# A graph network kernel: pair search moved into the first message pass, scatters into the feed-forward stages, two buffers for the relational rows

**Profiler page.** How to read it: one execution, slowest core, us unless ns; L and a number is a source line. 1 busy time by engine, 2 the same in 40 slices (tenths; PEclk the granted TensorE clock), 3 DMA queues, 4 the chain that set the end, 5 groups by cost and what they waited for, 6 DMA issues and landing times. The chain is left out here.

```text
span 4579.6 us, 54274 instructions
## 1 busy us (share of the span) xinstructions
PE 2819.1 (62%) x16062; PEld 2325.5 (51%) x16063; DVE 2228.5 (49%) x5468; ACT 832.3 (18%) x2163; POOL 1874.5 (41%) x1982
## 2 busy tenths in 40 slices
PE   3566646665666656650568346666769639947392
PEld 3455535554455445540556223346758539936382
DVE  7655645555555545566245547761254421144113
ACT  1122212222222222210112000002200113300020
POOL 4366546663666366636214667701200020020212
PEclk8788878887788877875769667767989769978696
DMA  6633323331333233312523133317756449945593
GB/s 156 225 91 90 84 61 89 90 90 54 89 91 89 52 90 90 91 31 105 182 56 95 48 94 94 94 39 254 243 196 233 140 171 329 308 155 176 178 339 127
DMA packets 358103, 607.68 MB, mean 133 GB/s; under 512 B 82185, under 2 KB 240187, under 8 KB 355131
## 3 DMA queue, kind: packets, MB, share of 16 engines
q1 hardware_dynamic: 245816, 357.76, 23.8%
q0 software_dynamic: 88640, 214.25, 16.7%
q10 hardware_dynamic: 23363, 32.26, 2.1%
HBM read 508.28 MB, written 95.81 MB: 132 GB/s over the span
## 5 line engine op out<-in xcount | busy, mean ns | idle before, releaser
L833 POOL DMA_INDIRECT gine_got<-gine_table,src x1056 | 1022.3, 968 | 601.7 <-issue 260.9
L893 PE MATMUL gine_p_sum<-gine_hot,gine_got 128*128 128x128 f32 x4224 | 837.8, 331 | 560.5 <-ACT gine_got L901 249.0
L893 PEld LDWEIGHTS gine_p_sum<-gine_hot,gine_got 128*128 128x128 f32 x4224 | 703.3, 236 | 707.8 <-issue 648.5
L922 DVE TENSOR_TENSOR gine_got<-gine_got,gine_p_edge 128x256 f32<-128x256 f32 x1056 | 437.2, 415 | 613.8 <-PE gine_p_edge L884 407.4
L901 ACT ACTIVATE gine_got<-gine_got 128x256 f32<-128x256 f32 x1056 | 439.0, 417 | 1183.3 <-issue 634.0
L488 POOL DMA_INDIRECT adjacency<-value,place x264 | 281.2, 1065 | 392.3 <-POOLq L54 185.0
L930 DVE TENSOR_TENSOR stack_acc<-stack_acc,gine_p_sum 128x256 f32 x1056 | 435.0, 412 | 3.9 <-issue 0.7
L883 PE MATMUL gine_p_edge<-gine_w_a,edge_space 128*128 128x256 bf16 x1056 | 335.3, 317 | 42.8 <-issue 34.8
L1398 PE MATMUL ffn_p_h<-ffn_xt,ffn_w 128*128 128x128 f32 x2864 | 345.8, 279 | 2.1 <-DMA ffn_w<-in_L_ffn_w 1.6
L1398 PEld LDWEIGHTS ffn_p_h<-ffn_xt,ffn_w 128*128 128x128 f32 x2864 | 336.2, 195 | 4.0 <-DMA ffn_w<-in_L_ffn_w 2.9
L884 PE MATMUL gine_p_edge<-gine_w_b,edge_space 128*128 128x256 bf16 x1056 | 334.4, 317 | 0.0
(11 more groups left out here) (399 smaller groups left out, 3345.3 us busy)
## 6 DMA issues: line engine op xcount, KB each, us to landing
gcn_a<-adjacency SPq DMA_DIRECT2D x270, 320.0 KB
ffn_w<-in_L_ffn_W SPq DMA_DIRECT2D x74, 1024.0 KB
ffn_w<-in_L_ffn_w SPq DMA_DIRECT2D x60, 1024.0 KB
ffn_w<-in_L_ffn_w SPq DMA_DIRECT2D x90, 512.0 KB
adjacency<-zero_row ACTq DMA_DIRECT2D x3, 7200.0 KB, 43.6
gine_got<-gine_table,src POOLq DMA_INDIRECT x1056
h_table<-score_rows SPq DMA_DIRECT2D x15, 1056.0 KB
edge_space<-dst_lines ACTq DMA_DIRECT2D x3, 2816.0 KB
```

Source lines behind the costliest of these rows:

```text
L833: pool.indirect_dma_start(got[:, c % RING, :], None, table, bass.IndirectOffsetOnAxis(ap=rows[:, c:c + 1], axis=0)).then_inc(gathered[c % ...
L893: ins = nc.tensor.matmul(p_sum[d % 4][:, half * P:(half + 1) * P], got[:, d % RING, half * P:(half + 1) * P], hot[:, d % HOTS, :], start=T ...
L922: nc.vector.tensor_tensor(got[:, c % RING, :], got[:, c % RING, :], p_edge[c % 4][:, 0:D], ALU.add).then_inc(summed, 1)
```

**Timings so far.**

| what | before |
|---|---|
| median of 3 runs | 4588.18 us |
| profiled execution's own time | 4581.3 us |
| its span | 4579.6 us |
| busy: PE / DVE / ACT / POOL | 2819.1 / 2228.5 / 832.3 / 1874.5 us |
| mean granted TensorE clock | 0.787 |
| PE busy in message passes, sums / edge terms (L893 / L883 and L884), 1056 chunks in all | 837.8 / 335.3 and 334.4 us |
| POOL gathers in message passes (L833) | 1022.3 us busy, 968 ns each, idle before them 601.7 us |
| relational rows: first and last store sent (L1924) | 2383.1 and 2542.0 us |
| scatters of the four feed-forward layers (L1292), one | 971 ns median; 15, 15, 30 and 30 of them |

**Computes.**

```python
# L0 graph layer: four message passes over all edges
for k in range(4):
    e = edge_attr @ eW[k] + eb[k]
    m = relu(x[src] + e)
    agg = segment_sum(m, dst, num_segments=N)
    h = relu(((1 + eps) * x + agg) @ W1[k] + b1[k]) @ W2[k] + b2[k]
# L1 graph layer: relational attention, 8 relations and 8 heads
h = x @ W[relation].T            # features of every node for each relation
score = leaky_relu(<h_src, attn_src> + <h_dst, attn_dst>)   # one for each edge
# feed-forward layers: tokens go to an expert (1, 8, 8 or 16 of them)
y = act(x_e @ w1[e] + b1[e]) @ w2[e] + b2[e]
```

**Modification.** The phase of `pair_edges` is gone. Its work is a class whose steps run inside the first of the four message passes, with one bank each for keys and totals, so that this pass has three banks instead of four for edge terms and for sums. The blanking of the adjacency tables is now sent by ScalarE's queue at the head of that pass. `scatter_tokens` is gone: its scatters, and the marking of lanes, stand at the head of `expert_blocks`, where the first weights and biases are loaded before the wait for the scatters. `relation_rows` has two buffers each for the rows and for the transposed features, and one smaller buffer for the picked scores. The value of the branch behind it is loaded ahead of it.

```diff
+class Pairs:
+
+
+    B, K = EC // G, 3
+    EK = EC // K
+
+    def __init__(self, nc, g, ph):
+        self.nc, self.g = nc, g
+        self.key, self.srcf, self.present = (ph.sb(f"pairs_{n}", [P, EC]) for n in ("key", "srcf", "present"))
+        self.same = ph.sb("pairs_same", [P, 2, G, P], BF16)
...
+        self.p_key, self.p_total = ph.ps("p_key", [P, G, P]), ph.ps("p_total", [P, self.EK, 4])
...
+    def prepare(self, v):
+        nc, g, key = self.nc, self.g, self.key
...
+    def products(self, pe, b):
+
+        nc, G_ = self.nc, range(G)
+        if b:
+            pe.wait_ge(self.compared, b)
+            if b > 1 and (b - 1) * G % self.EK == 0:
+                pe.wait_ge(self.taken, (b - 1) * G // self.EK)
+            for k in G_:
+                c = (b - 1) * G + k
+                ins = nc.tensor.matmul(self.p_total[:, c % self.EK, :], self.same[:, (b - 1) % 2, k, :], self.parts[:, c, :], start=True, stop=True)
+            ins.then_inc(self.summed, 1)
+        if b < self.B:
+            for k in G_:
+                c = b * G + k
+                ins = nc.tensor.transpose(self.p_key[:, k, :], self.key[:, c:c + 1].to_broadcast([P, P]), self.g.ident[:, :])
+            ins.then_inc(self.spread, 1)
+
+    def compare(self, v, b):
+
+        nc = self.nc
+        v.wait_ge(self.spread, b + 1)
+        if b >= 2:
+            v.wait_ge(self.summed, b - 1)
+        nc.vector.tensor_tensor(self.same[:, b % 2, :, :], self.p_key[:, :, :],
+                                self.key[:, b * G:(b + 1) * G].unsqueeze(2).to_broadcast([P, G, P]), ALU.is_equal).then_inc(self.compared, 1)
+
+    def take(self, v, k):
+
+        nc, some = self.nc, slice(k * self.EK, (k + 1) * self.EK)
+        v.wait_ge(self.summed, (k + 1) * self.EK // G)
+        nc.vector.tensor_reduce(self.total[:, some], self.p_total[:, :, 0:3], AX.X, ALU.add)
+        nc.vector.tensor_scalar(self.code[:, some], self.p_total[:, :, 3], self.inverse_i[:, 0:1].bitcast(F32), 2.5,
+                                ALU.mult, ALU.is_lt).then_inc(self.taken, 1)
...
-def gine_edges(nc, g, table, edge_w, acc):
+def gine_edges(nc, g, table, edge_w, acc, with_pairs=False):
...
+        pairs = Pairs(nc, g, ph) if with_pairs else None
+        NB = 3 if with_pairs else 4
+        p_edge = [ph.ps(f"p_edge{b}", [P, 512]) for b in range(NB)]
+        p_sum = [ph.ps(f"p_sum{b}", [P, 512]) for b in range(NB)]
...
+            if pairs:
+                pairs.make(pool)
...
+            if pairs:
+                pe.wait_ge(pairs.keyed, 1)
             for c in range(EC + 3):
+                if pairs and c % G == 0 and c <= EC:
+                    pairs.products(pe, c // G)
                 if c < EC:
 
-                    if c >= 4:
-                        pe.wait_ge(summed, c - 3)
-                    nc.tensor.matmul(p_edge[c % 4][:, 0:D], g.attrs_t[:, c, :], w_a[:, :], start=True, stop=False)
-                    nc.tensor.matmul(p_edge[c % 4][:, 0:D], g.attrs_t[:, c, :], w_b[:, :], start=False, stop=True).then_inc(edge_done, 1)
+                    if c >= NB:
+                        pe.wait_ge(summed, c - NB + 1)
+                    nc.tensor.matmul(p_edge[c % NB][:, 0:D], g.attrs_t[:, c, :], w_a[:, :], start=True, stop=False)
+                    nc.tensor.matmul(p_edge[c % NB][:, 0:D], g.attrs_t[:, c, :], w_b[:, :], start=False, stop=True).then_inc(edge_done, 1)
...
-                    if d >= 4:
-                        pe.wait_ge(added, d - 3)
+                    if d >= NB:
+                        pe.wait_ge(added, d - NB + 1)
...
+            if pairs:
+                g.adj.blank(act, g, 1)
...
+            if pairs:
+                pairs.prepare(v)
...
+                if pairs and c % G == 2 and c < EC:
+                    pairs.compare(v, c // G)
+                if pairs and c >= pairs.EK + 2 and (c - 2) % pairs.EK == 0:
+                    pairs.take(v, (c - 2) // pairs.EK - 1)
...
-            v.drain()
+                    nc.vector.tensor_tensor(a, a, p_sum[d % NB][:, 0:D], ALU.add).then_inc(added, 1)
+            v.drain()
+            if pairs:
+                pairs.place(v)
...
+            load_w2(0)
+            load_w1(1)
+            sp.wait_ge(placed, 16 * r.choices * T)
+            for n in range(3):
                 load_x(n)
             for n in range(1, nb + 1):
-                if n < nb:
+                if 1 < n < nb:
                     load_w1(n)
                 if n + 2 < nb:
                     load_x(n + 2)
-                load_w2(n - 1)
+                if n > 1:
+                    load_w2(n - 1)
...
+            for k in range(r.choices):
+                for t in range(T):
+                    pool.indirect_dma_start(slots, bass.IndirectOffsetOnAxis(ap=r.slot[:, k, t:t + 1], axis=0),
+                                            rows[:, t, :], None).then_inc(placed, 16)
...
+            if mark_lanes:
+                v.wait_ge(g.lanes_in, 48)
+                for k in range(0, EC, EC // 3):
+                    some = g.attrs_t[:, k:k + EC // 3, :]
+                    nc.vector.tensor_scalar(some, some, g.iota_part[:, 0:1], None, ALU.is_equal)
...
-        scatter_tokens(nc, g, xn, r, slots)
-        expert_blocks(nc, g, slots, results, r, i["L1_ffn_w1"], i["L1_ffn_b1"], i["L1_ffn_w2"], i["L1_ffn_b2"], ACT.Relu)
...
-        parts, left = ph.sb("parts", [P, T, 3, S], BF16), ph.sb("left", [P, T, S])
-        wt_sb, x_tile, rows = ph.sb("wt", [P, R, 2, D]), ph.sb("x_tile", [P, 2, P]), ph.sb("rows", [P, R, FULL])
+        parts = ph.sb("parts", [P, T, 3, S], BF16)
+        wt_sb, x_tile, rows = ph.sb("wt", [P, R, 2, D]), ph.sb("x_tile", [P, 2, 2, P]), ph.sb("rows", [P, 2 * R * FULL])
+        left = rows[:, 0:T * S].rearrange("p (t s) -> p t s", t=T)
+        rows = rows[:, :].rearrange("p (b r f) -> p b r f", b=2, r=R)
...
+            with sp.Fori(0, T // 2) as j:
+                for b in range(2):
+                    store_rows(j * 2 + b, b)
+            store_rows(T - 1, 0)
+            for b in range(2):
+                sp.wait_ge(written[b], 16 + 16 * len(range(b, T, 2)))
...
-            def one_pass(i, with_products):
-                if with_products:
-
-                    act.wait_ge(rows_done, i * units + units)
-                    act.sem_inc(turn, 1)
-                    nc.scalar.copy(x_tile[:, :, :], xt[:, bass.ds(i, 1), :, :].rearrange("p a k n -> p (a k) n")).then_inc(x_ready, 1)
-                if with_products:
-
-                    act.wait_ge(written, i * 16 + 16)
-                    act.sem_inc(turn, 1)
-                    nc.scalar.copy(rows[:, :, D:FULL], score_src[:, bass.ds(i, 1), :, :].rearrange("p a r h -> p (a r) h")).then_inc(rows_taken, 1)
-                    for b in range(units):
-                        act.wait_ge(rows_done, i * units + (b + 1 + units))
-                        nc.scalar.copy(rows[:, 2 * b:2 * b + 2, 0:D], p_rows[b % 2][:, :, :]).then_inc(rows_taken, 1)
-
-            with act.Fori(0, T) as i:
-                one_pass(i, True)
+            def load_x(i, p):
+                nc.scalar.copy(x_tile[:, p, :, :], xt[:, bass.ds(i, 1), :, :].rearrange("p a k n -> p (a k) n")).then_inc(x_ready, 1)
+
+            def one_pass(i, p, last=False):
+                if not last:
+                    load_x(i + 1, 1 - p)
+
+                act.wait_ge(written[p], (i - p) * 8 + 16)
+                act.sem_inc(turn, 1)
+                nc.scalar.copy(rows[:, p, :, D:FULL], score_src[:, bass.ds(i, 1), :, :].rearrange("p a r h -> p (a r) h")).then_inc(rows_taken, 1)
+                for b in range(units):
+                    act.wait_ge(rows_done, i * units + (b + 1 + units))
+                    nc.scalar.copy(rows[:, p, 2 * b:2 * b + 2, 0:D], p_rows[b % 2][:, :, :]).then_inc(rows_taken, 1)
+
+            load_x(0, 0)
+            act.wait_ge(split, 1)
+            with act.Fori(0, T // 2) as j:
+                for p in range(2):
+                    one_pass(j * 2 + p, p)
+            one_pass(T - 1, 0, last=True)
...
+            Phase.release(nc)
+            count = nc.values_load(order.unfit[0:1, 0:1], min_val=0, max_val=Windows.LANES * Windows.COUNT * P)
...
-        Phase.release(nc)
-        count = nc.values_load(order.unfit[0:1, 0:1], min_val=0, max_val=Windows.LANES * Windows.COUNT * P)
...
-            pair_edges(nc, g)
```

More of the change, by code:

```diff
@@ L377, in _ @@
                 load(sp, 0, k, registers)
+        sp.wait_ge(g.x_loaded, 32)
     @block.gpsimd
@@ new lines, with make, place @@
+class Pairs:
[5 more added lines that the diff above has]
+        self.same = ph.sb("pairs_same", [P, 2, G, P], BF16)
+        self.parts, self.left = ph.sb("pairs_parts", [P, EC, 4], BF16), ph.sb("pairs_left", [P, EC])
+        self.power_i, self.inverse_i = ph.sb("power_i", [P, 1], I32), ph.sb("inverse_i", [P, 1], I32)
+        self.lane1, self.dump, self.spot = ph.sb("lane1", [P, 1]), ph.sb("dump", [P, EC]), ph.sb("spot", [P, EC])
```

(128 more changed lines are left out.)

28 lines of the change are left out of this document (10 added, 18 removed).

**Effect.** Change in run time: -1.8%.

The changed kernel took 4506.46 us, the median of 4 runs (4498.54 to 4508.37), against 4586.69 us before: a ratio of 0.9822, 95% interval 0.9805 to 0.9839. The profiled execution's span fell from 4579.6 to 4496.9 us, and the mean granted clock of TensorE went from 0.787 to 0.793.

A forecast was written before the change was run, and what follows sets the result against it. The prediction held that no engine bounds the kernel throughout and priced it by stage: 20 us lost on the pair search, 32, 30 and 2 us gained elsewhere, -44 us in sum, giving 4544 us, range 4500 to 4592.

The forecast's parts named there:

- main step: Pair search moved into the first message pass: TensorE and the chain around it hold that pass, so about 20 us lost.
- The bound of the message pass: Message pass: held by TensorE and the chain around it, with TensorE busy 1.43 us for each chunk.
- What the added products cost: First message pass: the search adds 58 us of TensorE work over 66 groups, some 40 of them lengthening the pass.
- three banks in place of four: First message pass: fewer banks shorten the run-ahead, costing perhaps 5 us more.
- The late start behind the blanking: Head of the first message pass: ScalarE's queue sends the blanking for 35.13 us before the relus, costing perhaps 20 us net.
- What left the path: Former pair phase: about 52 us leave the path, of which about 8 (keys and places) stay exposed in the message pass.
- The whole move: Pair search moved into the first message pass: by itself it loses about 20 us.
- The feed-forward stages: Four feed-forward layers: first weights and spread biases land during the scatters, gaining 8 us in each, 32 us.
- The relational rows: Relational row loop: two buffers take a pass from 11.4 to about 9.4 us, 30 us gained over 15 passes.
- the early branch value: Branch behind the relational rows: loading its value ahead of them gives 2 us.

**Why the prediction was right in its range and wrong in its main step.**

The main cause of the measured outcome: three parts of the change each took idle time off the path (27, 27 and 18 us when each was made alone), and the largest surprise, the pair search, cost little in its new place because a message pass is paced by its gathers and not by TensorE. With half of the gathers of three passes left out and all products kept, a pass fell from 404 to 265 us and the kernel by 415 us.

**The bound of the message pass: wrong.** The prediction took the pass to be held by TensorE, with 1.43 us busy for each chunk. That number was the sum of three groups of the profile's page, and the records of such matmuls overlap in time. Merged, so that overlapping time counts once, they show TensorE busy for 256 of 404.7 us, 0.97 us a chunk: the three groups sum to 1507 us for four passes, the merged time to 1026. The Trainium skill, in "Perfetto Trace Analysis" (Identifying the Most-Contended Engine), warns that matmul busy time is a poor measure of how near the engine is to its limit, because pipelined instructions look smaller in the trace. This case's trace agrees that the measure misleads, but the sum of these groups errs the other way, upward. GpSimd's gathers were at hand and read past: 385.4, 384.9, 384.5 and 385.0 us from first to last gather in the four passes before, 384.2, 384.8 and 384.4 in passes 2 to 4 after. A time so constant, while the granted clock of TensorE went from 0.79 to 0.81, points at what sets the pace, and leaving half of the gathers out showed it.

**What the added products cost: wrong, the step that turned a gain into a loss.** The forecast was 40 us for 58 us of added products, and 5 us for three banks in place of four. The pass grew by 17.3 us in all. Between its first and its last gather it grew by 12.9 us, and for 12.1 of them GpSimd stood once at the head, until the first sum behind the late relus freed a row buffer; over the rest of the gathers the added products cost about 1 us. The last 4.3 us lie behind the last gather; their cause isn't shown, but doubling the products didn't lengthen them. With the same products done twice the pass grew by 7.3 us more. Part of the room is the clock: it was granted at 0.81 before, at 0.87 in the pass with the search and at 0.90 with the doubled work, so 528 more matmul records raised TensorE's busy time by only 22 us, and 528 more by 20.5 us. The rest is TensorE's idle time behind the gathers, over a third of the pass.

**The late start behind the blanking: right in size.** Forecast at 20 us net. The first relu waited for ScalarE's queue until 166.29 us, and GpSimd stood with full buffers for 12.1 us of the 17.3 us that the pass lost. The reason was half of it. With the blanking on SyncE's queue the relus started 26 us earlier, yet the pass gained only 7.6 us (the kernel took 4499.1 us, which can't be told from 4506.5), because under the blanking (transfer share 1.03) the gathered rows themselves came late. The gather of the fifth chunk left GpSimd at 130.74 us and its add started at 157.65, 26.9 us later, where it was 4.7 us in the kernel before. The trace agrees here with what the Trainium skill says in "Perfetto Trace Analysis" (DMA Instruction — SWDGE (GPSIMD)): a gather's record ends when its descriptors are written and not when its rows have moved.

**What left the path: right.** 52 us forecast, 49.0 measured; of the 8 us said to stay exposed, some 3 did, the closing steps behind the pass, while the opening steps vanished in the wait for ScalarE. The whole move was forecast to lose 20 us. Alone it gained 27 us (ratio 0.9941, 0.9925 to 0.9958), and in the traces 33 us.

**The feed-forward stages: right.** 32 us were forecast for scatters that run while the first weights and biases load. Made alone, this part gave 27 us (ratio 0.9941, 0.9923 to 0.9959), in the traces 27. The mechanism is the one named: before, the second stage waited 8.1 us from its first turned tokens to its first product for biases still in flight; after, 1.4 us. A part is paid back later in the stages: first products started 6.6, 8.3, 10.7 and 12.9 us earlier, of which some 27 us were left. One reading was off and did no harm, as the sum didn't use it: 43.6 us were taken for one transfer of 7200 KB, but three of them were on their way together, at 361 GB/s in the pair phase, so 2 MB would take some 6 us (an estimate from that rate) and not 12.

**The relational rows: right mechanism, size off.** The prediction gave 30 us for two buffers and 2 us for the early branch value. Between first and last store the rows won what was forecast, 29.8 us (158.9 to 129.1), 11.4 to 9.2 us a pass, and ScalarE's wait for the store, 73.0 us in sum before, is gone. But the mean of 11.4 us hid two kinds of passes. In nine of 14 ScalarE waited 4 us for the store and a pass still took 9.3 to 9.5 us; the other five, with waits of up to 8.7 us, took 13.9 to 16.6 us, and most was won there. And the stage doesn't end with its stores. The score passes ride in the same loop and run on behind the rows: from the second to the sixteenth 23.9 us were won (154.5 to 130.6 us), of which 1.7 us were lost at the head and 2.7 us from the sixteenth to the last, where the smaller buffer for picked scores costs VectorE a drain in each group (7.69 us a pass in place of 7.22). That leaves 19.6 us. Alone, with the early value, the part gave 18 us (ratio 0.996, 0.9947 to 0.9972). The step that failed is to take a saving read off the stores, times 15 passes, for that of the stage. The early branch value wasn't measured by itself.

So the range of 4500 to 4592 us held 4506 us, 6 us from its edge, and with the wrong bound in its main step that is in part luck. The sum forecast a gain of 44 us where 82 were measured: the pair search missed by some 50 us to one side, and the other two parts together by some 15 to the other.

What stays open is what paces the gathers at 1.46 us each. GpSimd's own 0.95 us and 0.30 us between two make 1.25 us. The other 0.2 us are waits of some 1.5 us that come every five to seven gathers. The profile puts many of them down to TensorE's sums, that is to the 24 row buffers, but those were free: in the four passes before, every gather from the 25th on started at least 2.2 us after the end of the sum that had used its buffer. Gather 88 of the first pass, for one, started at 302.57 us after a wait of 1.56 us, and the sum had ended at 298.39. In the pass with the pair search the margin was smaller, 2.6 us in the median and 0.27 us at the least. Gathers of other sizes weren't tried.

**What to carry to other kernels.**

Work is cheap to move into a stage where the stage's pace is set by something else: find the resource whose time is the same in every repetition (here the gathers, 384 to 385 us) before pricing added work by the busiest engine. Take an engine's load from merged windows and not from the sum of its groups of rows, which count overlapping matmuls twice. Look at the single passes of a loop and not at their mean alone: the wait for the store cost time in five passes of 14. A large transfer put at the head of a stage costs twice, once in the queue of the engine that sends it and once in the landing of everything behind it, and moving it to another queue gave back only the first part here, 7.6 of 17.3 us.

**What the runs showed of the hardware that was not expected.**

- With the blanking in flight, ScalarE's queue took 40.87 us to send three transfers of 7200 KB, and no activation began in this time (first at 166.29 us). Sent by SyncE's queue they took about as long, 42.8 us, and ScalarE was free.
- TensorE's granted clock was higher in message passes where it had more to do in the same time: 0.81 before, 0.87 with the pair search, 0.90 with it done twice, 0.93 or 0.94 where half of the gathers were left out. These are means over its two levels, 1.2 and 2.4 GHz.
- A gather of 128 rows left GpSimd every 1.46 us while the transfer engines were busy for 0.31 of the time (87 GB/s). In the steady pass VectorE's add of a chunk started 25 to 29 us after its gather had left GpSimd, counted chunk by chunk, though the fifth of the first pass had needed 4.7 us.
- In the relational loop most stores of 1056 KB were done in some 4 us, but in five of 14 passes ScalarE waited 6.5 to 8.7 us for one. Why these took longer isn't shown.
